# Router on un-normed x1 with per-batch weights, shift folded into biases, halves read from PSUM, new engine orders and three input buffers

## The chip, the cores and the metric

The kernel runs on one core of one Trainium2 chip. The metric is the device time of one execution in microseconds. All text here is about engines of that core: PE (TensorE), ACT (ScalarE), DVE (VectorE), POOL (GpSimd), and SP (SyncE), which issues most DMAs.

## What is computed

One transformer block with conditioning, and a mixture of experts. B = 16 batches of T = 512 tokens, D = 256 features, 8 experts, 2 choices a token, capacity 1024 rows an expert and choice, 1024 hidden features. Reference, cut to what matters:

```python
mod = (silu(c) @ wmod).reshape(16, 6, 1, 256)
sa, ca, ga, sb, cb, gb = (mod[:, i] for i in range(6))
ga = (2 * (ga >= 0) - 1) * maximum(abs(ga), 0.25)      # gb the same way
h = layernorm(x) * (1 + ca) + sa
qkv = h @ Wqkv + bqkv                                  # q and k divided by their lengths
kv = sum over tokens of k * v                          # one row a batch
x = x + ga * ((q * kv) @ Wout + bout)                  # this is x1
h = layernorm(x) * (1 + cb) + sb                       # this is h2
scores = softmax(h @ router_w)                         # top 2 of 8 experts
# for each choice: the first 1024 tokens of each expert go through gelu(. @ w1) @ w2, weighted
x = x + gb * (moe(h) + bias)
```

## The kernel before

The program has two parts with a barrier between them. `attend_and_route` (the front) does attention and routing for one batch after another and writes each token's row of h2, with its weights and its number, to `expert_in` in DRAM. `experts` then does 32 blocks of 512 rows, four blocks an expert, and adds them to the output.

Every large product is made from three float32r products of high and low halves (hi x hi, hi x lo, lo x hi), so that each left and right operand exists as a rounded half and a rest.

**The front is a software pipeline written out by hand.** Each engine has a list of (stage, offset) pairs, at the end of its block. `pipeline` runs n from -3 to 17, and in step n each stage works on batch m = n + offset, in the order of the list. So the lists are the order of each engine's queue. In the kernel before, the steps do for PE: kv tiles of n+1, q lengths of n, transposes of the normed x of n+2, ranks of n-2, output of n, transposes of h2 of n-1, kv sums and q product of n+1, router of n-1 (L657). DVE (L932) mixes the routing of n-2, the attention of n and n+1 and the statistics of n+3. ACT (L520) has the norms, copies out of PSUM and high halves. POOL (L398) does scatter(n-2), xg(n+2) (x plus the gated output bias), the sum of the two halves of q squared for n+1 (`q_squares`, L344), the shift of h2(n) (`shifted`, L384), and the residual (`residual`, L364).

What a batch goes through: statistics and norm (L718 to L738, L422), transposes and modulation with scale and shift (L444), the low half (`h_rest`, L741), kv tiles with a bias product (L562), kv sums (L589), gated output weights (L772), q product and q halves (L578, L506, L756), q lengths (L600), output (L609), `attended` (x1 = output / length + xg, L789), second norm (L800, L431), scale (`scaled`, L833), shift (L384), transposes of h2 (L623), router (L632), top 2 and ranks (L839 to L930), scatter (L350).

**Loads and stores of the front** go through SP's queue, in program order; a wait there holds all that follows. `ahead(n)` (L295) issues: x(n+4), the gated bias row of n+4, the store of residual n (waits for POOL), and the gates of n+2 (waits for h2 of n). x, gates and bias rows have two buffers. Sixteen stores of 1 MB of zeros to `expert_in` are spread over the start; the first scatter waits for them all.

**Experts**: PE runs hidden and result products without a break; POOL gathers gates and the sum so far of each row by indirect DMA, and scatters the result (L1047). The gather of the sum so far of block m waits for the scatter of block m-1 to land (L1024).

Of the kernel before, what the change touches and what calls it, by code (L numbers as in the profile page):

```python
# [13 lines left out]
P = 128  # L14
# [16 lines left out]
GA, CB, SB, GB, GBBIAS, GABOUT = range(GATES)  # L31
# [40 lines left out]
def attend_and_route(nc, sb, ps, sem, x_rows, Wqkv, bqkv, Wout, bout, router_w, ffn_bias, cond, wmod,  # L72
# [7 lines left out]
    mod_cols = sb("mod_cols", [P, 2 * C, B])  # L80
    neg_gate = sb("neg_gate", [B, 2, D])
# [6 lines left out]
    bq_cols = sb("bq_cols", [P, C])  # L88
    bkv_f = sb("bkv_f", [P, 2 * D])
    bkv_part = sb("bkv_part", [P, 2 * D])  # L90
    bkv_r = sb("bkv_r", [P, 2 * D], F32R)
    pick_f = sb("pick_f", [P, P])
    pick_r = sb("pick_r", [P, P], F32R)
# [12 lines left out]
    xt = sb("xt", [P, 2, J, D])  # L106
    gates = sb("gates", [P, 2, ROW_GATES, D])
    bout_gate = sb("bout_gate", [P, 2, D])
# [5 lines left out]
    hT = sb("hT", [P, C, T])  # L114
# [13 lines left out]
    q_sq1 = sb("q_sq1", [P, T])  # L128
# [19 lines left out]
    h2T = sb("h2T", [P, C, T])  # L148
# [27 lines left out]
    cond_in, wmod_in, bias_in, wqkv_in, bqkv_in, small_in, first_w_in = map(  # L176
        sem, "cond_in wmod_in bias_in wqkv_in bqkv_in small_in first_w_in".split())
    zeros_out, gates_out = map(sem, "zeros_out gates_out".split())
    resid_out = [sem("resid_out0"), sem("resid_out1")]
    x_in = [sem("x_in0"), sem("x_in1")]  # L180
    gates_in = [sem("gates_in0"), sem("gates_in1")]
    bout_in = [sem("bout_in0"), sem("bout_in1")]
    scattered = [sem("scattered0"), sem("scattered1")]

    names = """ident0 ident1 consts0 silu_ready cT_ready cT_copied mod_ready cols_ready gate_sign gate_abs gate_min
      gates_ready wq_hi wq_lo bkv_hi bkv_ready zeros_ready rows_mod st1_ready mv1_ready
      ln1_ready rs1_ready nmr1_ready xn_ready xT_ready hT_ready hhi_ready hlo_ready kln_ready rk_ready
      kvc_done kvc_ready q_done qhi_ready qsq_ready qlo_ready qsq1_ready qn_done qln_ready rq_ready
      wog_ready wohi_ready wolo_ready o_done xg_ready x1_ready resid_ready st2_ready mv2_ready ln2_ready
      rs2_ready nmr2_ready xn2_ready h2c_ready h2_ready h2T_done h2T_ready log_done log_ready top_ready  # L190
# [30 lines left out]
    def pipeline(engine, stages, before=(None, None), ends=None):  # L221


        for n in range(-3, 4):
            if n == before[0]:
                before[1]()
            step(stages, n, n // 2, n % 2)
        for n in range(4, B + 2):
            step(ends if ends and n >= B else stages, n, n // 2, n % 2)

    with nc.Block() as block:
        @block.sync
        def _(sp):
# [5 lines left out]
            def load_x(m, i, par):  # L239
# [37 lines left out]
            for z in range(0, 3):  # L277
                store_zeros(z)
# [3 lines left out]
            for m in (0, 1):  # L282
                load_bout_gate(m, 0, m)
# [953 lines left out]
```

## Time and profile before

| | us |
|---|---|
| median of 3 runs | 1290.41 (1288.05 to 1292.09) |
| profiled execution | 1290.08, its span 1288.4 |
| PE busy | 1112.6 (86%), mean granted clock 0.92 |
| DVE, ACT, POOL busy | 586.8, 577.1, 732.0 |
| front: until the last scatter DMA is issued | 502.5 |
| experts: first instruction of ACT to the end | 505.9 to 1288.4 |

Busy times are sums over an engine's instructions; matmuls are pipelined and their ends are modelled. The granted clock is TensorE's, as a share of 2.4 GHz; it has the levels 1.2 and 2.4 GHz, so 0.5 and 1.0. In the timelines a row has its start in us, its length in us, engine, line, operation, tiles and form, how many instructions were merged, and in brackets the idle time of the engine before it and what released it.

### The profile page before, as it was taken

The page shows a single profiled execution, that of the slowest core. Times are in us where ns is not written, and L with a number is a line of the kernel's source. Part 1 is how long each engine was busy: PE and PEld are TensorE (multiplying, and loading weights), DVE is VectorE, ACT ScalarE, POOL GpSimd, SP SyncE. Part 2 cuts the span into 40 slices and gives each one's busy share as a digit, 9 for nine tenths or more (in the row PEclk, how much of TensorE's full clock was granted, in tenths as well). Part 3 has the DMA queues.
Part 4 walks back from the last instruction along what each step waited for, and adds up shares of the span by engine and source line. Part 5 has one row for each costly group of instructions (what it writes and reads, how often), then busy time and mean ns, then how long its engine had stood idle before and what let it go on. Part 6 is the DMA issues. An engine that isn't in the chain of part 4 may idle for free.

```text
span 1288.4 us, 18872 instructions
## 1 busy us (share of the span) xinstructions
PE 1112.6 (86%) x6990; PEld 1000.2 (78%) x6990; DVE 586.8 (46%) x1438; ACT 577.1 (45%) x917; POOL 732.0 (57%) x691
## 2 busy tenths in 40 slices
PE   4897777677777651999999999999999999999993
PEld 2777776567777540899999999999999999999983
DVE  4575555544555551444443444443444443444331
ACT  2685555545555311543444443444443444443430
POOL 1145566666556666355665566566565665675553
PEclk8998888878888865999999999999999999999996
DMA  7952223223333223332243242242242242322221
GB/s 250 400 201 102 91 97 104 105 96 106 127 115 117 83 87 132 104 135 99 85 152 98 84 153 96 82 163 92 81 162 87 89 160 82 100 92 81 83 70 49
DMA packets 52923, 151.08 MB, mean 117 GB/s; under 512 B 11013, under 2 KB 21592, under 8 KB 50784
## 3 DMA queue, kind: packets, MB, share of 16 engines
q1 hardware_dynamic: 28256, 83.27, 18.7%
q0 software_dynamic: 24576, 66.62, 15.1%
q8 instruction: 55, 0.90, 0.3%
q14 instruction: 36, 0.29, 0.1%
HBM read 91.28 MB, written 59.34 MB: 117 GB/s over the span
## 4 chain that ended last, share of the span: by engine, by line
PE 58%; DMA 1%; issue 1%; DVE 0%; POOL 0%; ACT 0%; POOLq 0%; DVEq 0%
PE ps_h L1120 9%; PE ps_y L1134 9%; PE ps_h L1122 9%; PE ps_h L1121 9%; PE ps_y L1136 9%; PE ps_y L1135 9%; PE ps_x L1106 2%; DMA xin<-expert_in 0%; POOL out_dram L1036 0%; DMA so_far<-out_dram,ids 0%; POOL so_far L1029 0%; DMA out_dram<-y,ids 0%; DVE y L1191 0%; DVE y L1184 0%; DVE xT_lo L1158 0%
## 5 line engine op out<-in xcount | busy, mean ns | idle before, releaser
L1173 DVE TENSOR_TENSOR g_lo<-g,g_hi 128x1024 fp32r<-128x1024 f32 x128 | 156.8, 1225 | 408.7 <-ACT g_hi L1082 408.7
L1078 ACT ACTIVATE g<-ps_h 128x1024 f32<-128x1024 f32 x128 | 131.2, 1025 | 412.5 <-PE ps_h L1122 412.5
L1134 PE MATMUL ps_y<-w_hi,g_hi 128*128 128x256 f32 x1024 | 292.8, 286 | 9.0 <-DVE y L1184 8.4
L1136 PE MATMUL ps_y<-w_hi,g_lo 128*128 128x256 f32 x1024 | 289.3, 283 | 0.0
L1135 PE MATMUL ps_y<-w_lo,g_hi 128*128 128x256 f32 x1024 | 288.8, 282 | 0.0
L1036 POOL DMA_INDIRECT out_dram<-y,ids x128 | 136.4, 1066 | 180.5 <-DVE y L1191 147.9
L358 POOL DMA_INDIRECT expert_in<-h,row x128 | 140.8, 1100 | 161.7 <-DVE h L887 114.9
L1120 PE MATMUL ps_h<-xT_hi,w_hi 128*128 128x512 f32 x512 | 203.2, 397 | 2.5 <-DVE xT_lo L1158 2.5
L1134 PEld LDWEIGHTS ps_y<-w_hi,g_hi 128*128 128x128 f32 x1024 | 193.8, 189 | 13.5 <-DVE y L1184 8.6
L1122 PE MATMUL ps_h<-xT_hi,w_lo 128*128 128x512 f32 x512 | 202.6, 396 | 0.0
L1121 PE MATMUL ps_h<-xT_lo,w_hi 128*128 128x512 f32 x512 | 202.1, 395 | 0.0
L1029 POOL DMA_INDIRECT so_far<-out_dram,ids x128 | 147.6, 1153 | 93.4 <-DMA out_dram<-y,ids 59.1
L1135 PEld LDWEIGHTS ps_y<-w_lo,g_hi 128*128 128x128 f32 x1024 | 194.1, 190 | 4.3
L1136 PEld LDWEIGHTS ps_y<-w_hi,g_lo 128*128 128x128 f32 x1024 | 193.6, 189 | 0.0
L1021 POOL DMA_INDIRECT gb<-gates_dram,ids x128 | 161.4, 1261 | 38.9 <-issue 38.4
L1082 ACT ACTIVATE g_hi<-g 128x1024 fp32r<-128x1024 f32 x128 | 135.8, 1061 | 4.1
L1122 PEld LDWEIGHTS ps_h<-xT_hi,w_lo 128*128 128x128 f32 x512 | 96.7, 189 | 22.7
L1120 PEld LDWEIGHTS ps_h<-xT_hi,w_hi 128*128 128x128 f32 x512 | 96.8, 189 | 19.8 <-issue 2.8
L1121 PEld LDWEIGHTS ps_h<-xT_lo,w_hi 128*128 128x128 f32 x512 | 97.2, 190 | 17.1
L605 PE MATMUL ps_s<-ones_f,q_sq 128*128 128x1 f32 x128 | 27.1, 333 | 90.9 <-POOL q_sq L348 90.9
L605 PEld LDWEIGHTS ps_s<-ones_f,q_sq 128*128 128x128 f32 x128 | 26.3, 302 | 96.5 <-POOL q_sq L348 96.2
L1184 DVE SCALAR_TENSOR_TENSOR y<-ps_y,share,gb 128x256 f32<-128x256 f32 x128 | 61.4, 479 | 15.6 <-PE ps_y L1136 15.6
(165 smaller groups left out, 1821.7 us busy)
## 6 DMA issues: line engine op xcount, KB each, us to landing
expert_in<-zeros SPq DMA_DIRECT2D x16, 1040.0 KB, 11.5
xin<-expert_in SPq DMA_DIRECT2D x32, 520.0 KB, 3.6
w_raw<-in_L_ffn_w SPq DMA_DIRECT2D x16, 1024.0 KB, 6.2
gates<-gates_dram SPq DMA_DIRECT2D x16, 640.0 KB, 4.5
xt<-in_L_attn_x SPq DMA_DIRECT2D x16, 512.0 KB, 3.6
out_dram<-resid SPq DMA_DIRECT2D x16, 512.0 KB, 2.9
bout_gate<-gates_dram SPq DMA_DIRECT2D x16, 128.0 KB, 3.5
expert_in<-h,row POOLq DMA_INDIRECT x128, 2.5
```

Of the source, the lines that this page charges most:

```text
L358: pool.indirect_dma_start(out=expert_in, out_offset=bass.IndirectOffsetOnAxis(ap=at, axis=0), in_=h2_of(m, par)[:, j], in_offset=None, bou ...
L1021: pool.indirect_dma_start(out=gb[:, m % 2, j], out_offset=None, in_=gates_dram, in_offset=index(m, j, SEL)).then_inc(gb_in[m % 2], 16)
L1029: pool.indirect_dma_start(out=so_far[:, m % 2, j], out_offset=None, in_=out_flat, in_offset=index(m, j, TOK), bounds_check=B * T - 1, oob_ ...
L1036: pool.indirect_dma_start(out=out_flat, out_offset=index(m, j, TOK), in_=y[:, m % 2, j], in_offset=None, bounds_check=B * T - 1, oob_is_er ...
L1082: act.activation(g_hi[:, m % 2, 2 * q:2 * q + 2], g[:, q % 2], ACT.Copy).then_inc(ghi_ready, 1)
L1120: pe.matmul(to, w1_hi[:, w, c, fs], xT_hi[:, par, c], start=(c == 0), stop=False)
L1121: pe.matmul(to, w1_hi[:, w, c, fs], xT_lo[:, par, c], start=False, stop=False)
L1122: last = pe.matmul(to, w1_lo[:, w, c, fs], xT_hi[:, par, c], start=False, stop=(c == C - 1))
L1134: pe.matmul(to, g_hi[:, par, f, rows], w2_hi[:, w, f], start=(f == 0), stop=False)
L1135: pe.matmul(to, g_hi[:, par, f, rows], w2_lo[:, w, f], start=False, stop=False)
L1136: last = pe.matmul(to, g_lo[:, par, f, rows], w2_hi[:, w, f], start=False, stop=(f == FC - 1))
L1173: dve.tensor_tensor(g_lo[:, m % 2, 2 * q:2 * q + 2], g[:, q % 2], g_hi[:, m % 2, 2 * q:2 * q + 2].bitcast(F32), ALU.subtract).then_inc(glo ...
```

## The change

- **Router.** Before, the router's product was made from h2 (scaled and shifted). Now PE transposes x1 as soon as DVE has it (`x1_turn`, offset 0) and multiplies by router weights that are scaled for the batch (`router_cb`); sums over these weights and over the shift (`router_sums`, PE and DVE, once) and the row's mean and deviation complete the logits on DVE (`logit_rest`, `logits_out`). Routing and scatter move from offset -2 to -1.
- **Shift of the first norm** goes into biases for each batch (`bq_cols` now one column a batch, `bkv_r` 48 rows: 16 high, 16 unused, 16 low, picked by `pick_r`), made in the set-up by PE and DVE.
- **Halves** of h come straight out of PSUM: ACT writes `hT_hi`, DVE `hT_lo`; `hT` and its copy are gone. `q_squares` on POOL is gone; PE adds up 16 products instead of 8.
- **Orders** of all engines are new, and the second batch has stages of its own (`second_turned` and so on). `shifted` and `residual` are now one step later than attention (offset -1).
- **Three buffers** for x, gates and bias rows; `ahead(n)` loads x, bias row and gates of n+3.
- **Set-up**: wmod comes in two DMAs, row gates are grouped.
- **Experts**: for odd m the gather of the sum so far is issued ahead of the scatter of m-1 and doesn't wait for it.

The diff, cut to its core:

```diff
-            def ahead(n, i, par):
-                if not isinstance(n, int) or n + 4 < B:
-                    load_x(n + 4, i + 2, par)
-                    load_bout_gate(n + 4, i + 2, par)
-                store_resid(n, i, par)
-                if not isinstance(n, int) or n + 2 < B:
-                    load_gates(n + 2, i + 1, par)
+            def load_x(m):
+                after(sp, "xg_ready", m - 2)
+                after(sp, "xn_ready", m - 2)
+                sp.dma_start(xt[:, m % 3], x_rows[m]).then_inc(x_in[m % 3], 16)
+            def load_gates(m):
+                after(sp, "h2_ready", m - 2)
+                after(sp, "resid_ready", m - 2)
+                sp.dma_start(gates[:, m % 3], gate_rows_of(m)[:, 0:ROW_GATES]
...
+            def ahead(n):
+                if n + 3 < B:
+                    load_x(n + 3)
+                    load_bout_gate(n + 3)
+                if n < 2:
+                    for z in range(9 + 4 * n, min(13 + 4 * n, ZSTORES)):
+                        store_zeros(z)
+                store_resid(n, n // 2, n % 2)
+                if n + 3 < B:
+                    load_gates(n + 3)
+
+            for n in range(B - 4):
+                ahead(n)
             sp.dma_start(w1_raw[:, :, :], w1[0].rearrange("(c p) f -> p c f", p=P)).then_inc(first_w_in, 16)
             sp.dma_start(w2_raw[:, :, :], w2[0].rearrange("(c p) d -> p c d", p=P)).then_inc(first_w_in, 16)
             for n in range(B - 4, B):
-                ahead(n, n // 2, n % 2)
+                ahead(n)
...
-            pipeline(pool, [(scatter, -2), (x_gated, 2), (q_squares, 1), (shifted, 0), (residual, 0)],
-                     (2, lambda: pool.wait_ge(zeros_out, 16 * ZSTORES)))
+            pipeline(pool, [(residual, -1), (x_gated, 1), (shifted, -1), (scatter, -1)])
...
-                    last = act.activation(hT[:, c], ps_T[:, c], ACT.Identity,
-                                          scale=mod_cols[:, C + c, bass.ds(m, 1)],
-                                          bias=mod_cols[:, c, bass.ds(m, 1)])
-                last.then_inc(s["hT_ready"], 1)
-                act.wait_ge(s["hT_ready"], m + 1)
-                after(act, "q_done", m - 1)
-                act.activation(hT_hi[:, par], hT[:, :, :], ACT.Copy).then_inc(s["hhi_ready"], 1)
+                    last = act.activation(hT_hi[:, par, c], ps_T[:, c], ACT.Identity, scale=mod_cols[:, C + c, m:m + 1])
+                last.then_inc(s["hhi_ready"], 1)
...
-            pipeline(act, [(k_first, 1), (norm1, 2), (out_weights, 0), (k_rest, 1), (q_length, 0), (modulated, 2),
-                           (deviation1, 3), (share_parts, -2), (h2_turned, -1), (norm2, 0), (q_parts, 1)],
-                     (-1, small_loads))
+            pipeline(act, [(modulated, 2), (k_tile(0), 1), (norm2(0), -1), (k_tile(1), 1), (norm2(1), -1),
+                           (k_tile(2), 1), (norm2(2), -1), (k_tile(3), 1), (norm2(3), -1), (k_length, 1),
+                           (second_modulated, 1),
+                           (share_parts, -1), (q_length, 0), (deviation1, 3), (norm1, 3), (x1_turned, 0),
+                           (out_weights, 1), (deviation2, 0), (q_parts, 1)])
...
+            def x1_turn(m, i, par):
+                pe.wait_ge(s["x1_ready"], m + 1)
+                after(pe, "hhi_ready", m + 3)
+                after(pe, "hlo_ready", m + 3)
...
-                        last = pe.matmul(ps_log[:, j * E:(j + 1) * E], h2T[:, c, j * P:(j + 1) * P],
-                                         router_sb[:, c], start=(c == 0), stop=(c == C - 1))
+                        last = pe.matmul(ps_log[:, j * E:(j + 1) * E], x1T[:, c, j * P:(j + 1) * P],
+                                         router_cb[:, c, m], start=(c == 0), stop=(c == C - 1))
...
-            pipeline(pe, [(kv_tiles, 1), (q_lengths, 0), (x_turned, 2), (ranks, -2), (output, 0), (h2_turn, -1),
-                          (kv_sums, 1), (q_product, 1), (route, -1)], (-1, setup_waits),
-                     [(h2_turn, -1), (ranks, -2), (route, -1)])
+            pipeline(pe, [(x_turned, 2), (kv_tiles, 1), (second_turned, 1), (router_columns, 1), (ranks, -1),
+                          (router_sums_of, 0), (q_lengths, 0), (output, 0), (kv_sums, 1),
+                          (x1_turn, 0), (q_product, 1), (route, 0)], (-1, row_products), (-1, setup_waits))
...
+            pipeline(dve, [(logits_out, -1), (best, -1), (best_no, -1), (chosen_out, -1), (marks, -1), (kv_tile(0), 1),
+                           (h_rest, 2), (kv_tile(1), 1), (q_rest(0), 0), (kv_tile(2), 1), (q_rest(1), 0),
+                           (kv_tile(3), 1), (second_rest, 1), (router_parts, 1), (router_rows, 0), (ranks_out, -1), (own_ranks, -1), (rank_sums, -1), (row_parts, -1),
+                           (row_sums, -1), (rows_out, -1), (share_sums, -1), (first_weight, -1), (second_weight, -1),
+                           (scaled, -1), (last_shifted, -1), (last_residual, -1),
+                           (norm1_stats((0, 1, 2, 3)), 3), (norm1_mean, 3), (norm1_shift, 3),
+                           (attended, 0), (norm2_stats, 0), (norm2_mean, 0), (sums_out, 1), (gated_weights, 1),
+                           (norm2_shift, 0), (logit_rest, 0), (gated_rest, 1)],
+                     (-2, setup), (-1, rest_of_setup))
...
             def gather_so_far(m):
-                if m > 0:
+                if m > 0 and m % NB == 0:
                     pool.wait_ge(y_out[(m - 1) % 2], 16 * J * visits(m - 1))
...
             for m in range(1, M):
+                if m % NB:
+                    gather_so_far(m)
                 scatter(m - 1)
                 if m + 1 < M:
                     meta(m + 1)
-                gather_so_far(m)
+                if m % NB == 0:
+                    gather_so_far(m)
```

## Rows read from the trace of the kernel before

**Rows 1.** Windows: start:end, length, busy us by engine, PEclk, DMA share, GB/s.

```profile
232.30:260.20 27.90, 21.20 (x131) 18.99 (x131) 14.70 (x61) 15.53 (x38) 17.29 (x16) 0.87 0.30 106
...
700.00:1240.00 540.00, 540.00 (x3502) 490.42 (x3501) 230.84 (x309) 231.77 (x218) 329.39 (x325) 1.00 0.32 105
```

**Rows 2.** Timeline of PE: start, length, line; the sums for the query lengths.

```profile
72.17 0.95 PE L605 MATMUL ps_s<-ones_f,q_sq 128*128 128x1 f32 x8
...
232.33 1.87 PE L605 MATMUL ps_s<-ones_f,q_sq 128*128 128x1 f32 x8 [6.69 <-POOL q_sq L348]
...
260.22 1.86 PE L605 MATMUL ps_s<-ones_f,q_sq 128*128 128x1 f32 x8 [6.69 <-POOL q_sq L348]
...
456.50 1.86 PE L605 MATMUL ps_s<-ones_f,q_sq 128*128 128x1 f32 x8 [10.81 <-POOL q_sq L348]
```

**Rows 3.** Timeline of POOL: first scatter DMA, q_sq, and a residual pass.

```profile
245.49 1.19 POOL L358 DMA_INDIRECT expert_in<-h,row  x1 [8.48 <-DVE h L887]
...
258.88 1.29 POOL L348 TENSOR_TENSOR q_sq<-q_sq 128x512 f32<-128x512 f32 x1
...
459.15 2.38 POOL L371 TENSOR_TENSOR resid<-x,gates 128x1024 f32<-128x1024 f32 x1
```

**Rows 4.** Timeline of ACT: a k copy; the first instruction of the experts.

```profile
248.80 0.38 ACT L467 ACTIVATE k_sb<-ps_kv 128x256 f32<-128x256 f32 x1
...
505.86 1.91 ACT L1068 ACTIVATE w_hi<-w_raw 128x2048 fp32r<-128x2048 f32 x1 [25.57 <-PEq L231]
```

**Rows 5.** Timeline of DVE in the front: statistics, x1, ranks, a full pass.

```profile
16.20 1.39 DVE L723 BATCH_NORM_STATS2 st<-xt 128x6 f32<-128x256 f32 x4
...
18.61 0.16 DVE L738 SCALAR_TENSOR_TENSOR neg_mr<-mv,rs 128x4 f32<-128x4 f32 x1 [0.60 <-ACT rs L420]
...
234.62 0.75 DVE L723 BATCH_NORM_STATS2 st<-xt 128x6 f32<-128x256 f32 x2 [7.17 <-DMA xt<-in_L_attn_x]
...
239.87 1.66 DVE L796 SCALAR_TENSOR_TENSOR x<-ps_qo,rq,xg 128x256 f32<-128x256 f32 x4 [1.26 <-PE ps_qo L620]
...
459.17 2.43 DVE L902 TENSOR_TENSOR rank_own<-rank_all,onehot 128x64 f32<-128x64 f32 x1
...
474.91 0.23 DVE L894 TENSOR_TENSOR rank_all<-ps_m,seen 128x64 f32<-128x64 f32 x1 [0.71 <-PE ps_m L652]
...
476.84 1.22 DVE L829 TENSOR_TENSOR resid<-x,gates 128x1024 f32<-128x1024 f32 x1
```

**Rows 6.** Timeline of PE: where the rate changes, one step's parts, the last block.

```profile
237.25 0.28 PE L619 MATMUL ps_qo<-wo_lo,q_hi 128*128 128x256 f32 x1
...
239.61 1.03 PE L628 MATMUL ps_T<-ident,h 128*128 128x128 f32 x8
...
242.18 0.47 PE L584 MATMUL ps_qo<-hT_hi,wqkv_hi 128*128 128x512 f32 x1
...
246.77 0.49 PE L569 MATMUL ps_kv<-bkv_r,pick_r 128*128 128x512 f32 x1
...
253.14 0.40 PE L574 MATMUL ps_kv<-wqkv_hi,hT_lo 128*128 128x512 f32 x1
...
267.92 0.30 PE L620 MATMUL ps_qo<-wo_hi,q_lo 128*128 128x256 f32 x1
...
1253.92 0.36 PE L1134 MATMUL ps_y<-w_hi,g_hi 128*128 128x256 f32 x1 [0.67 <-issue]
```

**Rows 7.** Timeline of SP: the issue of the load of x in one step.

```profile
231.09 0.33 SPq L242 DMA_DIRECT2D xt<-in_L_attn_x  x1
```

**Rows 8.** DMA issues of the page: out<-in, count, KB each, median us to landing.

```profile
w_raw<-in_L_ffn_w SPq DMA_DIRECT2D x16, 1024.0 KB, 6.2
gates<-gates_dram SPq DMA_DIRECT2D x16, 640.0 KB, 4.5
```

**Rows 9.** Timeline of DVE at the end: the last block's sums.

```profile
1270.18 0.43 DVE L1191 TENSOR_TENSOR y<-y,so_far 128x256 f32<-128x256 f32 x1 [12.66 <-DMA so_far<-out_dram,ids]
...
1276.41 0.42 DVE L1191 TENSOR_TENSOR y<-y,so_far 128x256 f32<-128x256 f32 x1
```

More of the change, by code:

```diff
@@ L219, in step, with pipeline @@
             stage(m, i + (par + off) // 2, (par + off) % 2)
[L221 to L226, printed above, removed]
+    def pipeline(engine, stages, *setups):
+        for n in range(-3, B + 2):
+            for at, setup in setups:
+                if n == at:
+                    setup()
             step(stages, n, n // 2, n % 2)
-        for n in range(4, B + 2):
-            step(ends if ends and n >= B else stages, n, n // 2, n % 2)
     with nc.Block() as block:
@@ L545, in _, with mod_columns, mod_rows @@
-            last.then_inc(s["rows_mod"], 1)
+            def mod_columns(group, chunk):
+                for f in range(C):
+                    at, cols = group * C + f, slice(chunk * D + f * P, chunk * D + (f + 1) * P)
+                    for c in range(C):
+                        last = pe.matmul(ps_m[:, at * B:(at + 1) * B], wmod_sb[:, c, cols],
+                                         silu_cT[:, c], start=(c == 0), stop=(c == C - 1))
+                return last
+            def mod_rows(bank, chunk):
+                for c in range(C):
+                    last = pe.matmul(bank, silu_cT[:, c], wmod_sb[:, c, chunk * D:(chunk + 1) * D],
+                                     start=(c == 0), stop=(c == C - 1))
+                return last
@@ L600, in q_lengths @@
             def q_lengths(m, i, par):
-                pe.wait_ge(s["qsq1_ready"], m + 1)
-                after(pe, "log_ready", m - 1)
+                pe.wait_ge(s["qsq_ready"], m + 1)
+                after(pe, "slog_ready", m)
                 for j in range(J):
-                    last = pe.matmul(ps_qn[:, j:j + 1], q_sq1[:, j * P:(j + 1) * P], ones_f[:, 0:1],
-                                     start=True, stop=True)
+                    for c in range(C):
+                        last = pe.matmul(ps_qn[:, j:j + 1], q_sq[:, c, j * P:(j + 1) * P], ones_f[:, 0:1],
+                                         start=(c == 0), stop=(c == C - 1))
                 last.then_inc(s["qn_done"], 1)
@@ L733, in norm1_mean, with setup, rest_of_setup @@
                 last.then_inc(s["mv1_ready"], 1)
+            def setup():
+                columns()
+                weight_parts()
+                biases()
+            def rest_of_setup():
+                query_bias()
+                row_gates()
             def norm1_shift(m, i, par):
```

442 lines of the change are left out of this document (257 added, 185 removed).

## The prediction

> **What bounds the kernel now.** I read the windows by stage first. The expert stage keeps PE at 100% at full clock and nothing in it is changed but its last block; one step of the front keeps PE at 21.2 of 27.9 us, granted clock 0.87 [rows 1]. So the change is decided in the front's 16 steps and at the two joints. The timeline of PE gives the pace of the front: its sums for the query lengths (L605), once a step, begin at 72.17 for batch 1, wait 6.69 us for POOL in the steady steps, and begin at 456.50 for batch 15 [rows 2]: 384.3 us for 14 steps, 27.5 each. POOL's timeline says why: its scatter can begin only when DVE has the weights, at 245.49 after 8.48 us of waiting, and the q_sq addition that PE waits for stands behind it and behind xg, from 258.88 to 260.17 [rows 3]. The loop is DVE, scatter (8 DMAs, 11.1 us from 245.49), xg, q_sq, PE, DVE.
>
> **What the change takes out.** q_sq leaves POOL (PE sums both halves, 8 more matmuls; 8 took 0.95 us at full clock [rows 2]), so PE no longer stands behind the scatter. POOL then has residual, xg and h2, passes of 2.38 us [rows 3], and the 11.1 us scatter, about 18.4 us a step, and residual(n) has several us to spare before DVE's x1(n+1). The hi/lo halves read PSUM directly: one ACT pass goes, DVE's h_rest becomes two passes from PSUM, and both stand under PE's kv tiles.
>
> With everything loaded in time the new loop is PE tiles, DVE, attended, PE. I set t = 0 where PE ends the last kv tile of a step. The k copy takes 0.38 on ACT [rows 4], the kv product of the same tile about as long, and with 0.2 for two handovers the rank chain begins near 1.0. From rank_all to the end of the weights and the start of the next full pass it is 474.91 to 476.84, 1.93 [rows 5]; `scaled` is a pass of the form of that last row, 1.22: it ends at 4.2. Statistics to neg_mr1 of the next x: 16.20 to 18.77, 2.57 [rows 5], to 6.8; attended 1.66 [rows 5] to 8.5; then PE: transposes 0.87 (239.61, less what the next operation overlaps), q_product and router 4.6 (242.18 to 246.77), transposes 0.87, kv tiles 6.5 (246.77 to 253.14 and the last 0.2) [rows 6]. A step would be about 21.5 us.
>
> **Where that fails: the load of x.** In the new DVE order the statistics of batch n+3 stand behind `scaled` of batch n-1. SP issues in order: load_gates(n+2) waits for h2 of n-1, and load_x(n+3) is queued behind it. The third buffer is free long before, but SP doesn't reach the load. So, within one step: `scaled` ends 4.2; POOL adds the shift, 2.38 [rows 3] and some 0.15 to start: 6.7; SP issues the gates and then x 0.45 later: 7.2. Alone, x was issued at 231.09 and the DVE that waited for it started at 234.62: 3.5 us [rows 5, 7]. Now 640 KB of gates are just ahead of it; gates took 4.5 us behind a 512 KB store [rows 8]. I take 4.2, between 3.5 and 4.9 (gates' 4.5 less the 0.45 head start, and 0.8 to move x itself). x lands at 11.4, DVE having been idle 7.2 us; attended ends at 15.6.
>
> In the Trainium skill, DMA: Bandwidth & Descriptors, section Queues, rings and completion order, descriptors of one queue are consumed in ring order on each DMA engine: by that x would queue wholly behind the gates, and the sum would be made with 4.9: 0.7 a step more, 1303. No row of this kernel has this pair.
>
> PE is idle from 6.8 (kv_sums end) to 15.7, longer than the 6.69 us after which, in the kernel before, it came back at the low clock: the 8 small matmuls that took 0.95 at 72.17 took 1.87 at 232.33, and the big ones were at the high rate again at 237.25 in one step and at 267.92 in the next, 4.9 and 7.7 us after PE had resumed [rows 2, 6]. So transposes, q_product and router take 7.4 to 9.1 us rather than 5.5; I take 8.3. Then transposes 0.87 and tiles 6.5: the step is 15.7 + 8.3 + 7.4 = 31.4, say **31.3 us**. Bounds: 29.6 (x in 3.5, short slow stretch) to 32.8 (4.9, long).
>
> **The sum**, against the profiled execution (span 1288.4, 1290.08 in all; the median of the runs is 1290.41, 0.3 higher).
> - Steps: x(4) to x(15) are loaded so, in steps 1 to 12. Eleven at 31.3 = 344.3. Step 12 has the two 1 MB expert weights in the queue ahead of x(15) (two of them landed in 6.2 us as the median [rows 8]; I add 4.5): 35.8. The last three zero stores stand behind x(4), and the first scatter waits for all: by the same two weights 3 MB are some 9 us and more, which puts POOL's next residual and xg on top of one rank chain and `scaled`: 2.2. The last two intervals have no load and no stall: PE work alone, 18.8 and 14.7. Together 415.8 for what took 384.3: **+31.5**.
> - Set-up: the first kv tiles come some 7 us earlier (DVE did the row gates before hT_lo; an estimate from the same durations in the new order), but the row gates now stand before the kv product of tile 0, and router columns, parts and sums come in between (about 4 us of PE waiting for DVE). I take -1.0 for the start of step 1, from -5 to +4.
> - Tail of the front: from 456.50 to the first expert instruction at 505.86 [rows 2, 4], 49.4 us, in which POOL did three scatters one after another. One step shallower, one of them is left over with the last: attended(15) 7 us after, route at the low clock, choice, ranks and weights to about 19.4, h2 20.7, scatter 10 us, joint 3.3: 34.3. **-15.1**, from -18 to -11.
> - End: for odd blocks the gather of the sum so far no longer stands behind the scatter. Now the last four gathers follow the scatter of block 30, DVE waits 12.66 us for them and adds the last tile at 1276.41 [rows 9]. Ahead of it they land before PE has the tiles; one tile is 24 matmuls of 0.118 (20 of them from 237.25 to 239.61), so four tiles from 1253.92 [rows 6] and DVE's two passes put the last sum at 1266.0: **-10.4** (-9 to -11). Even blocks keep their order.
>
> 31.5 - 1.0 - 15.1 - 10.4 = +5.0: 1295 us. The step bounds alone are -20 and +18 (12 steps), so 1275 to 1313.
>
> **Edits at no cost**: the set-up's split wmod load and the 48-row bias lie ahead of DMAs that PE waits for anyway; the bias matmul moved to the end of a tile is the same matmul; logit_rest and the scaled logits are four small DVE operations, inside stalls of PE or kv tiles.
>
> **Rivals.**
> - *Clock and load both kind.* If x lands in 3.5 us and the clock holds, or is back within the transposes, the step is 27.6 to 29: twelve of them give 1251 to 1268. Against it: each of 13 steps of before with an idle of 6.5 us or more (three of them in [rows 2]) came back slow. Chance 0.13.
> - *No stall at all.* If SP reached the load earlier than I read (or the statistics found x there), the step is 21.5, and 12 x 9.8 = 118 us go: near 1177. This is also the case in which the change does all it says. Against it: the in-order queue. 0.10.
> - *Slower: POOL's three passes lock out DVE.* rank_own (two SBUF inputs) took 2.43 us at 459.17 while POOL's residual ran from 459.15 for 2.38; the whole rank chain with rank_own in it takes 1.93 elsewhere [rows 3, 5]. Now residual and xg are one piece of 4.7 us right after the scatter, t = 18 to 22.8, on top of gated_weights, norm2_shift, logit_rest and gated_rest (two SBUF inputs each). By my times DVE loses some 3 us and is clear with the logits at 24.1, about 1.3 us before PE's tile 3 would wait for kv product 1. Beyond that point each us is paid: one more pass of 2.38 costs 1.1 to 2.3 a step, 13 to 28 in all: 1308 to 1323. 0.12.
>
> The Trainium skill, SBUF — State Buffer, section Who interferes with whom, says that a DVE instruction with two SBUF inputs contends with a GpSimd instruction that reads SBUF, and that the second to issue blocks fully. The 2.43 us row agrees; the rule is the third rival's mechanism and speaks against putting the passes together.
>
> **How the numbers follow.** The loop over the load: 0.65, 1295, own range 1275 to 1313. Of it about 0.14 lies below 1286.5, 0.17 within 0.3% of the median (about what a measurement of this kernel can tell from no change), 0.34 above 1294.3. With the rivals: faster 0.37, same 0.17, slower 0.46. The range leaves out the no-stall case (0.10) and the upper end of the third rival: 1255 to 1318.
>
> **What would show it.** In the steps 1 to 12: DVE's bn_stats idle some 7 us behind the DMA of xt; SP issuing gates and x back to back right after POOL's h2; PE waiting 8 to 9 us for x1 at its transposes, not for POOL; L605 starts 31 us apart, then 19 and 15; the last idle of DVE behind so_far gone. If steps are 22 us apart, the load was not late; if bn_stats doesn't wait and steps are still 28 or more, another loop holds.

## The result: 1345.8 us, 4.1% slower

The changed kernel takes 1345.8 us (median of four runs, 1333.8 to 1350.4) beside 1290.1 for the kernel before in the same comparison, a ratio of 1.0414 (1.0372 to 1.0457). The forecast was 1295, with a range to 1318. The profiled execution took 1350.15 us with a span of 1348.1, 59.7 more than the 1288.4 of before, where the prediction's sum had +5.0. Four stretches of the two timelines carry the difference:

| stretch | before | forecast | after |
|---|---|---|---|
| start of the query lengths of batch 1 | 72.17 | -1.0 | 81.09: +8.9 |
| 14 intervals, batch 1 to batch 15 | 384.3 | +31.5 | 456.0: +71.7 |
| batch 15 to the first expert instruction | 49.4 | -15.1 | 37.8: -11.6 |
| from there to DVE's last sum | 771.0 | -10.4 | 761.7: -9.3 |

So the two joints came within 3.5 us of the forecast, and the front's steps did not.

### The profile after

PE's timeline gives the pace as in [rows 2]: the query lengths (now L660) once a step, in windows of 1 us around their starts (so the counts are cut), for batches 1, 10, 13, 14 and 15.

```profile
81.09 1.14 PE L660 MATMUL ps_s<-ones_f,q_sq 128*128 128x1 f32 x9
...
384.23 0.92 PE L660 MATMUL ps_s<-ones_f,q_sq 128*128 128x1 f32 x7
...
494.06 1.14 PE L660 MATMUL ps_s<-ones_f,q_sq 128*128 128x1 f32 x9
...
522.13 1.03 PE L660 MATMUL ps_s<-ones_f,q_sq 128*128 128x1 f32 x8
...
537.13 1.21 PE L660 MATMUL ps_s<-ones_f,q_sq 128*128 128x1 f32 x5
```

Batch 12 starts at 452.42, so the eleven steady steps take 371.3 us, 33.75 each (forecast 31.3, before 27.5); step 12 takes 41.6 (35.8), the next 28.1 (18.8), the last 15.0 (14.7). The expert stage keeps its 100% at full clock; the step from 350.25 answers to the step of before in [rows 1]:

```profile
350.25:384.23 33.98, 25.34 (x146) 21.09 (x142) 19.38 (x65) 14.55 (x38) 15.05 (x13) 0.75 0.25 86
700.00:1240.00 540.00, 540.00 (x3504) 490.33 (x3503) 235.45 (x311) 234.72 (x220) 332.02 (x326) 1.00 0.34 110
```

PE is busy 25.3 of 34.0 us, and its granted clock is 0.75 in this step, 0.87 in the one of before. The waits between 100 and 500 us say where the idle comes from (engine, line, what it waited for, total, times, longest):

```profile
PE ps_T L684 <- DVE x L898: 106.6, 11, 16.8
DVE st L805 <- DMA xt<-in_L_attn_x: 101.6, 11, 16.8
...
ACT wo_hi L486 <- DVE wo_g L880: 29.6, 11, 3.0
```

PE waits for x1 and DVE for the load of x; PE's wait for POOL of [rows 2] is gone. The timelines of that one step, engine by engine, give each handover:

```profile
354.02 2.39 POOL L390 TENSOR_TENSOR h<-h2c,gates 128x1024 f32<-128x1024 f32 x1 [15.67 <-DVE h2c L950]
...
356.44 0.32 SPq L250 DMA_DIRECT2D gates<-gates_dram  x1
356.85 0.38 SPq L245 DMA_DIRECT2D xt<-in_L_attn_x  x1
...
362.54 1.41 DVE L805 BATCH_NORM_STATS2 st<-xt 128x6 f32<-128x256 f32 x4 [8.60 <-DMA xt<-in_L_attn_x]
...
365.24 1.66 DVE L898 SCALAR_TENSOR_TENSOR x<-ps_qo,rq,xg 128x256 f32<-128x256 f32 x4
...
366.96 1.97 PE L684 MATMUL ps_T<-ident,x 128*128 128x128 f32 x8 [8.64 <-DVE x L898]
...
375.04 1.07 PE L605 MATMUL ps_T<-ident,xn 128*128 128x128 f32 x8
```

With t = 0 at 349.94, the end of the last kv tile: h2 ends at 6.5 (forecast 6.7), x is issued at 6.9 (7.2), lands at 12.6 (11.4), attended ends at 17.0 (15.6), PE reaches the transposes of the next x at 25.1 (24.0), and the tiles end at 34.0 (31.3). (The last end is at 383.92.) Two terms are off. The landing took 5.7 us, where 4.2 was taken and 4.9 was the upper bound. And the four tiles take 8.05 us in place of 6.5. One tile's joint, in PE's timeline:

```profile
379.14 0.40 PE L619 MATMUL ps_kv<-wqkv_hi,hT_lo 128*128 128x512 f32 x1
379.46 0.50 PE L622 MATMUL ps_kv<-bkv_r,pick_r 48*128 48x512 f32 x1
379.89 0.50 PE L617 MATMUL ps_kv<-wqkv_hi,hT_hi 128*128 128x512 f32 x1
380.22 0.39 PE L618 MATMUL ps_kv<-wqkv_lo,hT_hi 128*128 128x512 f32 x1
```

and that of its weight loads:

```profile
378.90 0.19 PEld L619 LDWEIGHTS ps_kv<-wqkv_hi,hT_lo 128*128 128x128 f32 x1
379.46 0.18 PEld L622 LDWEIGHTS ps_kv<-bkv_r,pick_r 48*128 48x128 f32 x1 [0.37 <-issue]
379.89 0.19 PEld L617 LDWEIGHTS ps_kv<-wqkv_hi,hT_hi 128*128 128x128 f32 x1 [0.25 <-issue]
```

From one start to the next it is 0.32, 0.43 and 0.33 us around the bias matmul, where it is 0.23 to 0.24 elsewhere and was so around the bias matmul of before. The weight load of the 48-row matmul and the one behind it begin after 0.37 and 0.25 us of idle, each together with its own matmul and no longer beside the one before. The three intervals are 0.39 us longer than three of 0.23, once a tile.

Two more places show instructions of DVE that are held while POOL's passes run, the lock-out of the prediction's third rival. In set-up (timelines of POOL, DVE and PE) two of the router's parts, 0.28 each in other places, take 2.4 beside POOL's two xg passes:

```profile
33.26 4.81 POOL L376 TENSOR_TENSOR xg<-xt,bout_gate 128x1024 f32<-128x1024 f32 x2 [28.42 <-DMA bout_gate<-gates_dram]
...
33.40 2.44 DVE L768 TENSOR_TENSOR router_cb<-mod_cols,router_sb 128x128 f32<-128x128 f32 x1
35.76 2.46 DVE L768 TENSOR_TENSOR router_sb<-mod_cols,router_sb 128x128 f32<-128x128 f32 x1
...
42.88 1.97 PE L605 MATMUL ps_T<-ident,xn 128*128 128x128 f32 x8 [3.46 <-ACT xn L422]
```

The statistics of the next x and its norm stand behind them, so that PE comes back after 3.5 us, at the low clock. In step 13, which has no load to wait for, an operation of 0.17 us takes 4.67 beside residual and xg (POOL, 511.07 to 515.78), and PE waits 3.07 us for the kv product queued behind it:

```profile
511.14 4.67 DVE L984 TENSOR_TENSOR chosen<-top_no 128x8 f32<-128x8 uint32 x1
...
516.46 0.79 PE L617 MATMUL ps_kv<-wqkv_hi,hT_hi 128*128 128x512 f32 x1 [3.07 <-DVE kv L853]
```

At the end, DVE's timeline answers to [rows 9]: the wait of 12.66 us is 1.69 now, and the last sum starts 761.2 us after the first expert instruction (ACT, 574.90); in the kernel before it was 770.6.

```profile
1329.25 0.42 DVE L1314 TENSOR_TENSOR y<-y,so_far 128x256 f32<-128x256 f32 x1 [1.69 <-DMA so_far<-out_dram,ids]
...
1336.14 0.43 DVE L1314 TENSOR_TENSOR y<-y,so_far 128x256 f32<-128x256 f32 x1
```

### The profile page after: what moved, and what is told of

It is laid out like the page before. It is cut to its first block, busy times and chain, and to the rows that moved or that the text cites. A ratio compares the mean times of both kernels' runs of the same rounds, so it can differ in the third digit from the quotient of the medians.

```text
span 1348.1 us, 19293 instructions
## 1 busy us (share of the span) xinstructions
PE 1169.4 (87%) x7158; PEld 1024.9 (76%) x7158; DVE 653.4 (48%) x1504; ACT 561.9 (42%) x901; POOL 693.3 (51%) x675
## 4 chain that ended last, share of the span: by engine, by line
PE 56%; DMA 0%; DVE 0%; issue 0%; ACT 0%; POOL 0%; POOLq 0%
PE ps_y L1257 9%; PE ps_y L1259 9%; PE ps_y L1258 9%; PE ps_h L1243 9%; PE ps_h L1245 9%; PE ps_h L1244 9%; PE ps_x L1229 2%; DMA xin<-expert_in 0%; DVE xT_lo L1281 0%; ACT xT_hi L1186 0%; POOL out_dram L1156 0%; DVE y L1307 0%; DVE y L1314 0%; POOLq L1156 0%
## 5 line engine op out<-in xcount | busy, mean ns | idle before, releaser
L1141 POOL DMA_INDIRECT gb<-gates_dram,ids x128 | 154.2, 1205 | 38.5 <-issue 33.8
L354 POOL DMA_INDIRECT expert_in<-h,row x128 | 125.4, 980 | 65.6 <-issue 38.5
L390 POOL TENSOR_TENSOR h<-h2c,gates 128x1024 f32<-128x1024 f32 x15 | 35.7, 2377 | 200.7 <-DVE h2c L950 200.7
L684 PE MATMUL ps_T<-ident,x 128*128 128x128 f32 x128 | 30.0, 412 | 119.6 <-DVE x L898 119.2
L684 PEld LDWEIGHTS ps_T<-ident,x 128*128 128x128 f32 x128 | 23.7, 213 | 121.1 <-DVE x L898 121.1
L1245 PEld LDWEIGHTS ps_h<-xT_hi,w_lo 128*128 128x128 f32 x512 | 96.7, 189 | 22.8
```

Source lines behind the costliest of these rows:

```text
L1141: pool.indirect_dma_start(out=gb[:, m % 2, j], out_offset=None, in_=gates_dram, in_offset=index(m, j, SEL)).then_inc(gb_in[m % 2], 16)
L1245: last = pe.matmul(to, w1_lo[:, w, c, fs], xT_hi[:, par, c], start=False, stop=(c == C - 1))
```

## The experiments

All but one start from the changed kernel. Steps are counted from one start of the query lengths to the next.

| run | median us | ratio to before (95%) |
|---|---|---|
| changed kernel, again | 1339.5 (1334.9 to 1347.1) | 1.040 (1.035 to 1.045) |
| x issued a step earlier | 1253.1 | 0.972 (0.966 to 0.978) |
| bias matmul over 128 rows | 1313.4 | 1.017 (1.016 to 1.019) |
| x ahead of the gates, same moment | 1312.8 | 1.018 (1.015 to 1.021) |
| kernel before, end changed alone | 1280.1 | 0.991 (0.990 to 0.993) |
| x early, 128 rows | 1237.6 | 0.958 (0.955 to 0.962) |
| x early, 128 rows, POOL held back | 1208.4 | 0.938 (0.935 to 0.941) |
| POOL held back alone | 1334.8 | 1.037 (1.033 to 1.040) |
| expert weights behind x(15) | 1328.2 | 1.030 (1.028 to 1.032) |
| PE's idle filled | 1325.0 | 1.026 (1.024 to 1.029) |
| x early, 128 rows, POOL held, fill | 1189.7 | 0.921 (0.919 to 0.923) |

### Is it the load of x?

```diff
+            load_x(3)
+            load_bout_gate(3)
             def ahead(n):
-                if n + 3 < B:
-                    load_x(n + 3)
-                    load_bout_gate(n + 3)
...
+                if n + 4 < B:
+                    load_x(n + 4)
+                    load_bout_gate(n + 4)
                 store_resid(n, n // 2, n % 2)
                 if n + 3 < B:
                     load_gates(n + 3)
```

> The changed kernel with one edit: the load of x(n+4) and of its bout gate is issued before SP waits for residual(n) and for the h2 that the gates wait for, one step earlier. Nothing else moves. Theory (the loop over the load sets the step): bn_stats of DVE, which idles 8.2 to 8.5 us a step behind the DMA of xt, finds x there; the step falls from 33.75 to 23 to 26 us, step 12 (41.6) with it, because x(15) is then issued ahead of the two expert weights' 2 MB; 12 steps give 95 to 130 us back: 1215 to 1255. Rival 1 (the load only hides a stall that comes anyway, by POOL's scatter, residual and xg in one row): the wait of bn_stats goes, but attended or the kv tiles wait for POOL or for DVE instructions that are locked out, and the step stays at 29 or more: 1290 or more. Rival 2 (the granted clock is what holds): the idle goes but PE stays at the low clock and the step is 27 to 29: 1260 to 1290.

1253.1 us: 93 less than the first four runs and 86 less than the repeat. No wait for xt is left in the steady steps, and the step 12 that took 41.6 takes 28.1. The load's loop is shown as what set the step. But the steps are not at 23: the twelve from batch 1 to 13 take 27.4 on average, three of them 22.6 to 22.8 and nine 28.1 to 30.0. In eight of the nine a single instruction of DVE lasts as long as POOL's residual and xg together. DVE, POOL and PE in the step from 314.77:

```profile
331.30 5.28 DVE L964 TENSOR_TENSOR logits<-scaled_log,rest_log 128x32 f32<-128x32 f32 x1
...
331.77 2.42 POOL L370 TENSOR_TENSOR resid<-x,gates 128x1024 f32<-128x1024 f32 x1
334.12 2.40 POOL L379 TENSOR_TENSOR xg<-xt,bout_gate 128x1024 f32<-128x1024 f32 x1
...
338.61 0.50 PE L620 MATMUL ps_kv<-wqkv_hi,hT_hi 128*128 128x512 f32 x1 [2.80 <-DVE kv L856]
```

`logits` takes 0.19 us elsewhere. It has two SBUF inputs; it is held until both passes are done at 336.5, and PE then waits 2.80 us for the kv product behind it. So once the load is out of the way, the mechanism of the prediction's third rival is the next to cost time.

### The bias matmul

```diff
-  pe.matmul(to, pick_r[0:48, m:m + 1].broadcast_to([48, P]), bkv_r[0:48, :],
+  pe.matmul(to, pick_r[:, m:m + 1].broadcast_to([P, P]), bkv_r[:, :],
```

> The changed kernel with the bias matmul of the kv tiles over all 128 rows (of which 80 are zero) in place of 48; the weights are still one column broadcast. In the changed kernel the starts of the matmuls on either side of it are 0.33 and 0.43 us apart, and that of the next 0.33, in place of 0.23 each, and a tile takes 2.01 us in place of 1.63. Theory (a change of the number of rows between two matmuls costs, because the next weights are not loaded beside the running matmul): a tile takes 1.63, four tiles 6.5 in place of 8.05, all 16 steps are 1.5 us shorter, -24 us: 1320 to 1327. Rival (the weights that are one column read 128 times are slow to load, or it is the clock): the tile stays at 2.0 and the time at 1346 within its spread of some 8.

1313.4 us, 26 to 32 less and below the expected 1320 to 1327, and eleven steady steps of 32.3, 1.5 less each. Beside the second profile of the changed kernel (see below) its profiled span is 22.9 shorter: 19.2 between batches 1 and 15, the bias itself, and 3.6 ahead of batch 1, where the second profile has a held router part and this one has none. So the bias is worth about 20 us, and the rest is set-up. PE's timeline is even again over the same joint:

```profile
291.52 0.40 PE L619 MATMUL ps_kv<-wqkv_hi,hT_lo 128*128 128x512 f32 x1
291.76 0.39 PE L622 MATMUL ps_kv<-bkv_r,pick_r 128*128 128x512 f32 x1
291.99 0.39 PE L617 MATMUL ps_kv<-wqkv_hi,hT_hi 128*128 128x512 f32 x1
```

The weights are still one column read 128 times and the matmul still ends the tile, so it is the 48 rows that cost, not the broadcast or the place.

The 48 rows go with a second thing. PE's timeline of the changed kernel, then the same operation in the version with 128 rows, early x and POOL held back (its clock was granted in full there):

```profile
350.25 1.93 PE L660 MATMUL ps_s<-ones_f,q_sq 128*128 128x1 f32 x16
...
353.07 0.41 PE L675 MATMUL ps_qo<-wo_hi,q_lo 128*128 128x256 f32 x1
```

```profile
217.69 0.28 PE L679 MATMUL ps_qo<-wo_hi,q_lo 128*128 128x256 f32 x1
```

From 352.0 to 355.6 us the granted clock is 0.53, with no idle of PE ahead of it (1.00 in the 2 us before). The output products run so in 8 of the 11 steady steps of both profiles of the changed kernel, and in none of these steps in the four runs with 128 rows. It costs nothing that can be told in the changed kernel, as PE waits for x1 behind it; why the clock falls there is open.

### The place of x in the queue

```diff
                 store_resid(n, n // 2, n % 2)
+                if n + 4 < B:
+                    after(sp, "h2_ready", n + 1)
+                    load_x(n + 4)
                 if n + 3 < B:
                     load_gates(n + 3)
+                if n + 4 < B:
+                    load_bout_gate(n + 4)
```

> The changed kernel with SP issuing at the same moment (right after POOL's h2) first x(n+4), then the gates, then the bout gate, where it issued gates, x, bout. It tells the share of the gates in the landing of x: 5.5 us from issue now. Theory (the 640 KB ahead of x delay it): x is issued 0.45 earlier and lands in 3.5 to 4.2, the step falls by 1.7 to 2.4 us in 12 steps, 20 to 29 in all: 1317 to 1326. Rival (what delays x is sharing with the scatter's and with all other transfers, not its place in the queue): it lands in 5 or more, the step falls by the 0.45 alone: 1338 to 1342.

The median landing of x falls from 5.6 to 3.7 us, and that of the gates behind it rises from 4.3 to 5.0 (DMA issues, changed kernel first, then this one; the last number is the landing):

```profile
gates<-gates_dram SPq DMA_DIRECT2D x16, 640.0 KB, 4.3
xt<-in_L_attn_x SPq DMA_DIRECT2D x16, 512.0 KB, 5.6
```

```profile
gates<-gates_dram SPq DMA_DIRECT2D x16, 640.0 KB, 5.0
xt<-in_L_attn_x SPq DMA_DIRECT2D x16, 512.0 KB, 3.7
```

So the 640 KB ahead of x cost it 1.9 us. Steps fall to 32.2 on average, 1.5 less, under the expected 1.7 to 2.4 although x is there 2.2 us earlier: POOL's two passes now cover all of wo_g, which takes 5.8 to 6.1 us in eleven steps, and PE waits 0.4 to 1.7 us a step for a kv product. The total fell by 27 to 33 us, more than the expectation for the steps (20 to 29): this order also puts x(15) ahead of the expert weights, and step 12 falls from 41.6 to 31.7, which the expectation had not counted.

### The end alone

Edit: the kernel before with the changed experts stage and nothing else.

> The kernel before with only the change to the experts: for odd blocks the gather of the sum so far stands ahead of the scatter of the block before. Theory: the last idle of DVE, 12.66 us behind the gathers, goes, the end is 9 to 11 us earlier and nothing else moves: 1279 to 1281, of which the changed kernel has 9.3 between its first expert instruction and its last sum. Rival (gathers ahead of the scatter delay the scatters, whose order holds the y buffers, in the middle of the expert stage): less than 5 us or nothing, 1286 to 1290.

1280.1 beside 1291.2, 11.1 less, within a spread of 0.5 us; 9.0 of it lie between the first expert instruction and the last sum of its profile. The change to the end holds alone and does what was forecast.

### Early x and even tiles together, and POOL held back

The first run has both edits above; the second adds one wait on POOL, ahead of residual(n) and so of the xg behind it:

```diff
                 pool.wait_ge(s["x1_ready"], m + 1)
+                pool.wait_ge(s["onehot_ready"], m + 1)
```

> The early x load and the bias matmul over 128 rows together, nothing else. In the run with the early load alone 9 of 13 steps take 27 to 31 us and 4 take 22.6 to 22.8; the long ones hold a DVE instruction of 4.9 to 5.3 us (logits or chosen, normally 0.2) beside POOL's residual and xg, PE waits 2.8 us for the kv product behind it, and then runs at the low clock. Theory (two separate costs): the shorter tiles take off 1.5 us in each of 16 steps, 24 us: 1225 to 1232. Rival (with shorter tiles the logits fall on another place of POOL's passes): more steps escape, down to 1190, or more are caught, and the gain is under 10 us: 1243 or more.

> As the run before it, and POOL's residual(n) with the xg behind it begins only when DVE has written the marks of the chosen experts of batch n (one more wait on POOL, nothing taken out), so that the two passes run beside DVE instructions that read PSUM (kv products, hT_lo, q_lo). Theory (rival 3 of the prediction is what is left in the loop: two passes in one row lock out DVE's instructions with two SBUF inputs): no logits or chosen of 4.9 us, no wait of PE for the kv product of tile 1, steps of 20 to 22 us throughout, 1165 to 1190. Rival 1 (the 5 us are not of that kind, but DVE waiting for data): the same long instructions stay, and the time stays within 5 us of the run before or is longer, since POOL starts later. Rival 2 (POOL is the next loop: residual, xg, h2 and scatter are 18.4 us and now begin later): DVE's attended waits for xg or h2, and steps are 24 or more: 1210 or more.

1237.6: 15.5 less than early x alone, not 24 and not under 10. The tiles are shorter, but nine steps are caught and take 27.4 to 31.1 us; `chosen` (and twice `spread`), 0.17 to 0.19 long, takes 4.8 to 5.5 in them. With POOL held back none of these lasts over 0.5 us, no kv tile waits for DVE's product in the steady part, the steps from batch 5 to 13 are 23.8 to 24.0 and the time is 1208.4, another 29 less. A wait was added, nothing was taken out, and POOL starts later: that shows the lock-out as the cause of the steps of 27 us and more. It is above the expected 1165 to 1190, since the steps are 23.9, not 20 to 22. PE's timeline says why:

```profile
223.71 1.97 PE L688 MATMUL ps_T<-ident,x 128*128 128x128 f32 x8 [1.67 <-DVE x L902]
225.33 0.78 PE L638 MATMUL ps_qo<-hT_hi,wqkv_hi 128*128 128x512 f32 x1
```

After 1.67 us of idle, with 16 one-column matmuls ahead of it, PE runs at 1.2 GHz until 229.5 (granted clock 0.51): the transposes take 1.6 in place of 0.85, and nine big matmuls 0.43 in place of 0.23. Eight steps in a row look so.

### The lock-out in the kernel as it was changed

The same wait on POOL, alone.

> The changed kernel with only that wait of POOL on the marks, x loaded as late as before. There the passes fall on gated_weights (wo_g 3.3 to 3.9 us in place of 0.88), whose readers on ACT wait 3 us a step, but PE has 4.6 us of query product and 1.8 of router beside it. Theory (beside the load's stall the lock-out costs little or nothing): wo_g is back at 0.88, the wait of ACT goes, and the time falls by 0 to 10 us: 1336 to 1346, most of it in set-up and in steps 13 and 14, which have no stall. Rival (the lock-out is a large part of the 33.75 us step even there): 30 us or more go, under 1316.

1334.8, 4.7 and 11.0 us less than the two measurements of the changed kernel, whose spread is as large. wo_g takes 0.88 again and ACT's 29.6 us of waiting for it go, but the steady steps stay at 33.8. So beside the load's stall the lock-out of the steady steps is covered. Of set-up this run says nothing, as both xg passes there stand ahead of the first residual and of the new wait; and step 13 takes 20.4, as it also does without the wait in the next run.

### The changed kernel again

> The changed kernel once more, unchanged. Its four runs lay 16 us apart (1334 to 1350) and the profiled one was the slowest but one; in it set-up reached the first query lengths at 56.8 us, where two of the experiments reached them at 48.9 and 50.2, with the first kv tiles of batch 1 at the low clock behind a PE idle of 3.5 us. Theory (where the two xg passes of set-up meet DVE's router parts decides whether that idle and the low clock come; it is a matter of some tenths of a us): a profile with another set-up, starting step 0 between 49 and 57, and a median between 1334 and 1350. Rival (it is always so): 56 to 57 again.

1339.5 (1334.9 to 1347.1). In its profile batch 0 starts at 52.7, batch 1 at 74.3 in place of 81.1, and step 13 takes 20.4 in place of 28.1, while the eleven steady steps are 33.8 and step 12 is 41.6 as before. So the spread lies in these two places. In this profile one router part is held (2.43 us) and not two, and DVE's `chosen` not at all. The other profiles with 48 rows agree: batch 1 starts at 71.3 to 72.4 in the four with no router part held, at 81.5 in the one with two held ("PE's idle filled"). No run undoes the lock-out in set-up by itself.

### Step 12

```diff
-            for n in range(B - 4):
+            for n in range(B - 3):
                 ahead(n)
...
-            for n in range(B - 4, B):
+            for n in range(B - 3, B):
                 ahead(n)
```

> The changed kernel with the two 1 MB loads of the first expert's weights issued behind x(15) in place of ahead of it (one step later in SP's order). Step 12 was 41.6 us in both profiles, x(15) landing 12.9 us after its issue and 16.8 us of idle ahead of its statistics. Theory (the 2 MB ahead of x in the queue are the whole of it): step 12 falls to the 33.8 of the others, 7.8 us less: 1331 to 1334 beside the 1339.5 of the same kernel's second run (the low end of 1334 to 1350 moves to 1326). Rival (the 2 MB then collide with the residual's store, bout and gates of the last steps, or PE's long idle is not the only cost): step 12 still over 38, or step 13 longer by as much, no change.

1328.2, 11 us less than the repeat and 3 under the expected 1331 to 1334, and step 12 takes 32.4, not 33.8. DVE's statistics there wait 8.41 us for x(15), as in any other step; in the changed kernel it was 16.75. The theory holds; the order with x ahead of the gates had shown 31.7 for the same step.

### The price of the clock

```diff
+            def filler(m, i, par):
+                if 1 <= m <= 12:
...
+                    for _ in range(34):
+                        pe.matmul(ps_T[:, 0], wqkv_hi[:, 0, 0:P], wqkv_hi[:, 0, D:3 * D], start=True, stop=True)
```

> The changed kernel with 34 matmuls of no use in each of steps 1 to 12, written to a PSUM bank that the transposes behind them overwrite, between the kv sums and the transposes of x1, where PE idles 8.5 us: they price the clock apart from the wait. x is as late as before. Theory (the idle costs itself and then a stretch at 1.2 GHz): the transposes of x1 take 0.9 in place of 1.6, the query product 2.8 in place of 3.4 to 4.3, and the step falls by 1.3 to 2 us, 16 to 25 in all: 1315 to 1325. Rival (the engine's work, busy or not, brings the low clock): the granted clock stays under 0.85 in these steps, nothing is gained, or the fill itself runs slow, ends late and costs up to 8 us a step.

> The version with x early, the bias over 128 rows and POOL held back until the marks, and 7 matmuls of no use in steps 1 to 14 where PE idles 1.6 us ahead of the transposes of x1. There transposes and the first 9 matmuls of the query product run at 1.2 GHz, 2.5 us more than at 2.4. Theory (even that short idle costs the clock): the step falls from 23.9 to 21.4, which is the 21.5 that the prediction worked out for a loop without a stall, 13 x 2.5 = 32 us: 1174 to 1182. Rival (the 16 one-column matmuls ahead of the idle bring the low clock as well, so the fill does not help): steps stay at 23.5 or more, 1203 to 1212.

The first: 1325.0, 14 to 21 less; steps of 32.9, only 0.9 less where 1.3 to 2 were expected, so the total met its range with help from elsewhere (step 13 takes 20.4 in its profile). The granted clock of the stretch is 0.95 (0.76 without), and PE's timeline shows the fill, and the transposes and the query product behind it at the high rate:

```profile
256.12 7.98 PE L692 MATMUL ps_T<-wqkv_hi 128*128 128x512 f32 x34
264.77 1.09 PE L684 MATMUL ps_T<-ident,x 128*128 128x128 f32 x8 [0.68 <-DVE x L905]
265.62 0.48 PE L634 MATMUL ps_qo<-hT_hi,wqkv_hi 128*128 128x512 f32 x1
...
270.20 1.07 PE L605 MATMUL ps_T<-ident,xn 128*128 128x128 f32 x8
```

From x1's transposes to the next x's it is 5.4 us here, beside 7.8 on average without the fill (6.7 to 8.1). But only four of the eleven steady steps reach that: in the other seven the fill is over 2.0 to 2.8 us before x1, the clock falls again, and it is 7.0. On average 1.4 us come back. And in the four fast steps a tile then waits 0.8 to 0.9 us for a kv product (0.3 on the average of all). The second: 1189.7, and the steps without a stall or a lock-out are 21.3 us in place of 23.9:

```profile
239.87 1.86 PE L696 MATMUL ps_T<-wqkv_hi 128*128 128x512 f32 x7
241.58 1.09 PE L688 MATMUL ps_T<-ident,x 128*128 128x128 f32 x8
242.42 0.48 PE L638 MATMUL ps_qo<-hT_hi,wqkv_hi 128*128 128x512 f32 x1
```

The total missed the expected 1174 to 1182. The nine steps from batch 4 to 13 gain 22.3, but those of batches 2 and 3 (28.8 and 24.8; 27.4 and 25.1 without the fill) do not, and batch 1 starts 3.8 later. POOL's first scatter waits 13.4 us for the zero stores just ahead of these two steps (13.8 without the fill); how much of that could be had was not tried. This version is the best of all and beats both kernels: 7.9% under the kernel before.

## Why the prediction failed

**Right: the loop and its path.** The wait moved where it was said, from POOL to DVE behind the load of x, because SP issues in order; taking that order away gave 86 to 93 us back. In the step shown, issue, low clock after the idle (8.1 us for what was put at 8.3) and the rank chain were within 0.3; over the eleven steady steps the low stretch is 7.8. The rival without a stall is refuted for the changed kernel, and the one of a kind load and clock too. The step of 21.5 without a stall was measured at 21.3 once the stall, the lock-out, the 48 rows and the low clock were gone; with the first three gone it was 23.9, so even that rival would have missed without more edits.

**Failed: "I take 4.2, between 3.5 and 4.9".** x lands 5.6 us after its issue, above the bound. The upper bound moved x in 0.8 us behind the gates; the landings leave 1.8 (5.6 + 0.45 - 4.3). In the twelve steps that is +1.4 each, 17 us. The Trainium skill, DMA: Bandwidth & Descriptors, section Queues, rings and completion order, says that each DMA engine consumes a queue's descriptors in ring order. The run with x ahead of the gates agrees: 3.7 for x, and it is the gates that land later.

**Failed: "the bias matmul moved to the end of a tile is the same matmul".** It was not: over 48 rows in place of 128 it breaks the row of overlapped weight loads, 0.39 us a tile, 1.5 a step, 20 us in the thirteen intervals that have tiles. The run that undoes it gained 26 to 32 in all, of which the intervals explain about 20 and set-up the rest. The diff showed the 48; the step was put among the edits at no cost without a row. The Trainium skill, TensorE: Matmul & The Clock Gate, section Step-by-step: what each phase is for, says that a weight load's time goes by its columns and not by its rows. The trace agrees for the load itself (0.18 beside 0.19 us); what changed was when it began, after 0.37 us of idle.

These two are some 2.9 us a step; with the low stretch 0.5 shorter than put, the steady step is 33.75 in place of 31.3, 27 of the 54.7 us that the sum missed.

**Failed in size: step 12.** "I add 4.5" for 2 MB ahead of x(15): it landed 12.9 us after its issue, 7.2 more than the others. With the longer tiles that is 5.8 us more than forecast. Of the 2.2 for the zero stores little came: step 2 took 34.3, with rank_own held for 1.5 us. In three of the runs (128 rows, x ahead of the gates, POOL held back alone) it was held for 2.3 to 3.7 us and step 2 took 35.4 to 35.9, 2.6 to 4.2 more than the steps around it. So the mechanism was right, and that little of it came in the changed kernel looks like luck of timing.

**Failed: intervals without a load, and set-up.** Step 13 was put at 18.8 as "PE work alone" and took 28.1 (20.4 in the second profile), and the start of batch 1 was put at -1.0, up to +4, and came at +8.9 (+2.1 in the second profile, -1.5 to +0.2 in the first three experiments). Together these are 19.2 us. In both places the lock-out of the third rival shows, which was looked for in the steady steps alone. By comparison with the profiles in which neither `chosen` nor a router part is held, it is worth 7.7 us in step 13 (28.1 beside 20.4; another 1.5 are the longer tiles, 18.9 with 128 rows) and about 6 ahead of batch 0 (56.8 beside 50.1 to 50.8). A further 2.7 lie between batches 0 and 1 (24.3 beside 21.6), where part of PE's work ran at the low clock with no more of DVE held than in the second profile. The rival had the mechanism and missed the place: in the steady steps the two passes fall on wo_g, 3.3 to 4.1 us in place of 0.88, under the query product, and cost nothing that can be told from the spread.

**Near: the joints.** The tail gained 11.6, not 15.1 (the parts given for it, 20.7, 10 and 3.3, add up to 34.0 and not 34.3, so 15.4): h2 of batch 15 came 23.5 us after the query lengths, not 20.7, with PE at the low clock for the query lengths, the output and the route. The end gained 9.3 (forecast 10.4, bounds 9 to 11); the first of the four gathers still comes 1.7 us late.

The sum of the misses: steady steps 27.0, step 12 5.8, zeros -2.2, steps 13 and 14 9.6 (1.5 of it the longer tiles again), set-up 9.9, tail 3.5, end 1.1 make 54.7.

## What to carry to other kernels

When a stage is made shallower, write out for each load which wait of its queue stands ahead of it and whether it is needed that late: here one issue moved a step forward turned +4% into -3%. Price every edit by a row of its own shape, the "same" matmul too. And ask of a rival's mechanism where else in the program it can strike, above all in the steps that have no stall to cover it.

## What the runs showed of the hardware

- A matmul of 48 rows between matmuls of 128 rows cost 0.39 us more than one of 128 rows (of which 80 were zeros), with the same broadcast weights.
- A DVE operation with two SBUF inputs that met two of GpSimd's passes in one row, 2.4 us each, was held through both: 0.17 to 0.19 us became 4.7 to 5.5, with inputs only 8 or 32 elements wide. The kv products, hT_lo and q_lo, with one input from PSUM, kept their times beside the same passes (0.42, 1.40 and 0.74 us). Making GpSimd wait gained 29 us. Whether parting the two passes would do was not tried.
- With early x, 128 rows and POOL held back, TensorE came back at 1.2 GHz after 1.6 to 1.8 us of idle behind 16 one-column matmuls, in eight steps in a row; seven matmuls of no use in that idle gave 2.6 us a step back. The idle alone does not decide it: in the version without the hold one step had the same 1.6 us and kept 2.4 GHz through its transposes and query product, and in the changed kernel the clock fell to 0.53 with no idle ahead.
- 512 KB landed in 3.7 us at the head of the queue's work, in 5.6 behind 640 KB, and in 12.9 behind 640 KB and 2 MB; with the 2 MB moved behind it, DVE's wait for it fell from 16.8 to 8.4 us.
